# Attention stage: three job banks, one bank for the sums, last maxima in the next step, steps written out

### Which function is being tuned?

```python
q = _heads(x @ Wq + bq); k = _heads(x @ Wk + bk); v = _heads(x @ Wv + bv)
att = jnp.einsum('bhqd,bhkd->bhqk', q, k) * scale
att = jnp.where(causal[None, None], att, -jnp.inf)
y = jnp.einsum('bhqk,bhkd->bhqd', jax.nn.softmax(att, axis=-1), v)
qc = _heads(x @ Wcq + bcq); kc = _heads(cross_input @ Wck + bck); vc = _heads(cross_input @ Wcv + bcv)
attc = jnp.einsum('bhqd,bhkd->bhqk', qc, kc) * scale
y = y + jnp.einsum('bhqk,bhkd->bhqd', jax.nn.softmax(attc, axis=-1), vc)
y = y.transpose(0, 2, 1, 3).reshape(x.shape[0], T, C)
return y @ Wp + bp
```

### What was edited?

The job banks ps_j become three, and the two banks ps_o become one. The sums of a group are issued in two chunks (key tile 0; then key tiles 1, 3 and 2), where there were three. The job n3, which turns the last group's maxima, moves from the last slot of a step to the fourth slot of the next, with its placing. The score blocks are spread over all 42 slots, where they took 40. All 18 steps are written out, where twelve were a loop.

```diff
--- before.py
+++ after.py
@@ -1006,9 +1006,9 @@
 
 UNITS = [(g, c, i) for g in range(NG) for c, n in enumerate((4, 4, 2)) for i in range(n)]
 NU = len(UNITS)
-CHUNKS = [(g, c) for g in range(NG) for c in range(3)]
+CHUNKS = [(g, c) for g in range(NG) for c in range(2)]
 NCH = len(CHUNKS)
-CHUNK_OF = [CHUNKS.index((g, c)) for g, c, _ in UNITS]
+CHUNK_OF = [CHUNKS.index((g, min(c, 1))) for g, c, _ in UNITS]
 LAST_UNIT = [max(u for u in range(NU) if CHUNK_OF[u] == k) for k in range(NCH)]
 
 SCORES = [(g, qt, h0, n) for g in range(NG) for qt, n in enumerate((4, 2, 1, 1)) for h0 in range(g * HG, (g + 1) * HG, n)]
@@ -1018,19 +1018,21 @@
 LAG = 2
 
 
-SLOTS = """c0 c1 kc v0 v1 y0 y1 t0 t1 q0 s0 k0 s1 p0 s2 p1 s3,n0 q1 w0 k1 vc w1 w2 w3,o0 n1,s4 r0 o1 s5 r1
-           s6 - s7 - n2 w4 w5 w6,o2 w7 r2,o3 - r3 - - n3""".split()
+SLOTS = """c0 c1 kc v0,n3 v1 y0 y1 t0 t1 q0 s0 k0 s1 p0 s2 p1 s3,n0 q1 w0 k1 vc w1 w2 w3,o0 n1,s4 r0 o1 s5 r1
+           s6 - s7 - n2 w4 w5 w6,o2 w7 r2,o3 - r3 - - -""".split()
 SLOTS = [[j for j in names.split(",") if j != "-"] for names in SLOTS]
 JOBS = [j for names in SLOTS for j in names]
-BANK = {j: p % 2 for p, j in enumerate(JOBS)}
+BANKS = 3
+BANK = {j: p % BANKS for p, j in enumerate(JOBS)}
 LEAD = [j for j in JOBS if j[0] in "tq" or j in ("k0", "k1")]
 TAIL = [j for j in JOBS if j[0] in "yp"]
-FRONT = [j for j in JOBS if j not in LEAD + TAIL]
-CLASS = {j: name for name, jobs in (("lead", LEAD), ("front", FRONT), ("tail", TAIL)) for j in jobs}
-AHEAD = {"lead": 2, "front": 1, "tail": -1}
-MEMBERS = {"lead": LEAD, "front": FRONT, "tail": TAIL}
-ON_BANK = {kind: [[j for j in jobs if BANK[j] == i] for i in range(2)] for kind, jobs in MEMBERS.items()}
-SCORED_IN = [[s for s in range(NS) if s * (len(SLOTS) - 2) // NS == u] for u in range(len(SLOTS))]
+OWN = ["n3"]
+FRONT = [j for j in JOBS if j not in LEAD + TAIL + OWN]
+MEMBERS = {"lead": LEAD, "front": FRONT, "own": OWN, "tail": TAIL}
+CLASS = {j: name for name, jobs in MEMBERS.items() for j in jobs}
+AHEAD = {"lead": 2, "front": 1, "own": 0, "tail": -1}
+ON_BANK = {kind: [[j for j in jobs if BANK[j] == i] for i in range(BANKS)] for kind, jobs in MEMBERS.items()}
+SCORED_IN = [[s for s in range(NS) if s * len(SLOTS) // NS == u] for u in range(len(SLOTS))]
 HALF = NU // 2
 
 
@@ -1078,8 +1080,8 @@
         r = n.sb("r", [P, QT, D])
         mhalf, lnv, lnr = (n.sb(s, [P, QT]) for s in ("mhalf", "lnv", "lnr"))
         bn, mv = n.sb("bn", [P, QT, 6]), n.sb("mv", [P, QT, 2])
-        ps_j = [n.psum(f"ps_j{i}", [P, 512]) for i in range(2)]
-        ps_o = [n.psum(f"ps_o{i}", [P, 512]) for i in range(2)]
+        ps_j = [n.psum(f"ps_j{i}", [P, 512]) for i in range(BANKS)]
+        ps_o = n.psum("ps_o", [P, 512])
         ps_s = [n.psum(f"ps_s{i}", [P, 512]) for i in range(2)]
         ps_w = [n.psum(f"ps_w{i}", [P, 512]) for i in range(2)]
 
@@ -1090,7 +1092,7 @@
         max_placed = [n.sem(f"max_placed{i}") for i in range(NG)]
         parts_out = [n.sem(f"parts_out{i}") for i in range(2)]
         ready = {kind: n.sem(f"{kind}_ready") for kind in MEMBERS}
-        cleared_on = {kind: [n.sem(f"{kind}_clear{i}") for i in range(2)] for kind in MEMBERS}
+        cleared_on = {kind: [n.sem(f"{kind}_clear{i}") for i in range(BANKS)] for kind in MEMBERS}
         front_ready, tail_ready, lead_ready = ready["front"], ready["tail"], ready["lead"]
         turn_high, q_high, q_mid, q_low = (n.sem(s) for s in ("turn_high", "q_high", "q_mid", "q_low"))
         c_high, kc_parts, kc_low, kc_masked, rdenc_set, vc_half, v_half, mc_set = (
@@ -1144,9 +1146,8 @@
             return not (isinstance(b, int) and b < 0)
 
         def over_steps(eng, step):
-            step(-2, 0)
-            step(-1, 1)
-            over(eng, B, step)
+            for b in range(-2, B):
+                step(b, b % 2)
 
         @block.sync
         def _(sp):
@@ -1206,6 +1207,8 @@
                     load_x(b + 2)
                 if front:
                     stack(b + 1, 1 - par, 1)
+                if shown("n3", b):
+                    place_max(b, par, 3)
                 if lead:
                     store_parts(b + 2, par)
                 if front:
@@ -1223,8 +1226,6 @@
                 if front:
                     place_max(b + 1, 1 - par, 1)
                     place_max(b + 1, 1 - par, 2)
-                if front:
-                    place_max(b + 1, 1 - par, 3)
             over_steps(sp, step)
             for i in range(2):
                 sp.dma_start(fw.xin[i][:], x2_d[i:i + 1].rearrange("o p q d -> (o p) q d")).then_inc(fw.x_loaded[i], 16)
@@ -1241,9 +1242,10 @@
 
             def cleared(names, name, b):
 
-                others = [j for j in names if BANK[j] != BANK[name]]
-                if others:
-                    pe.wait_ge(*clear(others[-1], b))
+                for i in range(BANKS):
+                    own = [j for j in names if BANK[j] == i]
+                    if own:
+                        pe.wait_ge(*clear(own[-1], b))
 
             def job(name, b, npar):
 
@@ -1336,16 +1338,17 @@
 
             def outputs(b, par, k):
                 g, c = CHUNKS[k]
-                first = UNITS.index((g, c, 0))
                 pe.wait_ge(cut, NU * b + LAST_UNIT[k] + 1)
                 if c == 0:
-                    wait(pe, y_set, NG * b + g - 1)
+                    wait(pe, y_set, NG * b + g)
                     pe.wait_ge(*clear("v0", b))
                     pe.wait_ge(*clear("v1", b))
-                for kt in ((0,), (1, 3), (2,))[c]:
+                for kt in ((0,), (1, 3, 2))[c]:
+                    kind = (0, 1, 2, 1)[kt]
+                    first = UNITS.index((g, kind, 0))
                     for j in range(HG):
-                        unit, at0 = ((first + j, 0), (first + j, 0 if kt == 1 else 384), (first + j // 2, 256 * (j % 2)))[c]
-                        mm = pe.matmul(ps_o[g % 2][j * VW:(j + 1) * VW, kt * P:T], val[par][:, kt, g * HG + j, :],
+                        unit, at0 = ((first + j, 0), (first + j, 0 if kt == 1 else 384), (first + j // 2, 256 * (j % 2)))[kind]
+                        mm = pe.matmul(ps_o[j * VW:(j + 1) * VW, kt * P:T], val[par][:, kt, g * HG + j, :],
                                        pt[unit % RING][:, at0:at0 + T - kt * P], start=kt == 0, stop=kt == 2)
                 mm.then_inc(summed, 1)
 
@@ -1353,7 +1356,7 @@
 
                 pe.wait_ge(out_copied, NG * b + g + 1)
                 for q in range(QT):
-                    mm = pe.transpose(ps_o[g % 2][:, q * P:(q + 1) * P], so[:, q * P:(q + 1) * P], ident[:])
+                    mm = pe.transpose(ps_o[:, q * P:(q + 1) * P], so[:, q * P:(q + 1) * P], ident[:])
                 mm.then_inc(out_turned, 1)
 
             def step(b, par):
@@ -1370,8 +1373,8 @@
                         job(name, of_batch(name, b), 1 - par)
                     if back(b) and u - LAG in LAST_UNIT:
                         outputs(b, par, LAST_UNIT.index(u - LAG))
-                    if back(b) and u - 2 * LAG in LAST_UNIT[2::3]:
-                        turn_out(b, LAST_UNIT[2::3].index(u - 2 * LAG))
+                    if back(b) and u - 2 * LAG in LAST_UNIT[1::2]:
+                        turn_out(b, LAST_UNIT[1::2].index(u - 2 * LAG))
                     if shown("c0", b):
                         for s in SCORED_IN[u]:
                             scores(b + 1, 1 - par, s)
@@ -1434,9 +1437,9 @@
 
             def copy_out(b, g):
 
-                act.wait_ge(summed, NCH * b + 3 * (g + 1))
+                act.wait_ge(summed, NCH * b + 2 * (g + 1))
                 wait(act, out_turned, NG * b + g)
-                act.activation(so[:], ps_o[g % 2][:], ACT.Copy).then_inc(out_copied, 1)
+                act.activation(so[:], ps_o[:], ACT.Copy).then_inc(out_copied, 1)
 
             def feed_high(k):
                 act.wait_ge(fw.par_loaded, 160)
@@ -1457,8 +1460,8 @@
                             middle(name, b + 2)
                     if is_last(b) and u in FEED_SLOTS:
                         feed_high(FEED_SLOTS.index(u))
-                    if back(b) and u - LAG in LAST_UNIT[2::3]:
-                        copy_out(b, LAST_UNIT[2::3].index(u - LAG))
+                    if back(b) and u - LAG in LAST_UNIT[1::2]:
+                        copy_out(b, LAST_UNIT[1::2].index(u - LAG))
             over_steps(act, step)
             for name in TAIL:
                 job(name, B - 1)
@@ -1602,6 +1605,7 @@
                     src = bank[:].rearrange("p (q h v) -> p q h v", h=HG, v=VW)
                     if i == 0:
                         wait(dve, tail_ready, at("y1", b - 2))
+                    wait(dve, *(clear(f"r{i - 1}", b) if i else clear("r3", b - 1)))
                     dve.reciprocal(rdenc[:], src[:, :, :, HD]).then_inc(rdenc_set, 1)
                     dve.wait_ge(rdenc_set, NG * b + i + 1)
                     dve.tensor_tensor(y[npar][:, :, i * HG:(i + 1) * HG, :], src[:, :, :, 0:HD],
@@ -1633,7 +1637,7 @@
 
```

(8 more changed lines are left out.)

### Where does the old version spend its time?

The page is one execution under the profiler, slowest core; times in us unless marked ns, Lnnn a source line. Parts: engine busy times, 40 slices in busy tenths (PEclk is TensorE's granted clock), DMA queues, the critical chain, the costliest instruction groups (busy, mean ns, idle before and its releaser), DMA issues. The chain is left out here.

```text
span 2369.2 us, 43729 instructions
## 1 busy us (share of the span) xinstructions
PE 2083.2 (88%) x13056; PEld 1417.3 (60%) x13056; DVE 1555.6 (66%) x2761; ACT 1140.0 (48%) x2247; POOL 879.3 (37%) x1276
## 2 busy tenths in 40 slices
PE   6787958999999957899998989989989999987998
PEld 5665847777777744555555555555555555534554
DVE  6896435655555536677776767767767678743776
ACT  6774233343333322555554545545555555563554
POOL 3444624454444431333333323333333333341222
PEclk9998979999999978999999999999999999997999
DMA  3443021111122225324342432334233434211222
GB/s 108 139 141 125 0 71 63 61 54 71 62 71 71 72 63 99 91 59 96 93 90 58 102 97 73 84 76 96 73 95 65 97 81 102 46 58 41 75 89 71
DMA packets 104512, 188.27 MB, mean 79 GB/s; under 512 B 27800, under 2 KB 77848, under 8 KB 98184
## 3 DMA queue, kind: packets, MB, share of 16 engines
q1 hardware_dynamic: 104328, 185.97, 29.1%
HBM read 110.07 MB, written 58.79 MB: 71 GB/s over the span
## 5 line engine op out<-in xcount | busy, mean ns | idle before, releaser
L1452 ACT ACTIVATE at_pt<-at_ps_w 128x512 f32<-128x512 f32 x640 | 373.9, 597 | 270.6 <-PE at_ps_w L1333 265.8
L1679 DVE TENSOR_REDUCE at_mneg<-at_ps_s 128x1 f32<-128x384 f32 (+3 forms) x704 | 437.0, 635 | 93.2 <-PE at_ps_s L1322 91.1
L1535 POOL TENSOR_SCALAR_AFFINE_SELECT at_pt<-at_pt 128x256 f32<-128x256 f32 (+1 forms) x640 | 231.7, 366 | 590.6 <-ACT at_pt L1452 586.9
L1321 PE MATMUL at_ps_s<-at_ks,at_qs 96*128 96x128 bf16 (+3 forms) x1024 | 263.5, 309 | 21.5 <-DMA at_ks<-parts_d 12.7
L1333 PE MATMUL at_ps_w<-at_qs,at_ks 97*128 97x512 bf16 (+3 forms) x1024 | 246.0, 303 | 20.2 <-issue 16.5
L856 POOL TENSOR_TENSOR ml_m_lo<-ml_m,ml_m_hi 112x512 fp32r<-112x512 f32 x96 | 132.2, 1378 | 251.2 <-ACT ml_m_hi L784 251.1
L1321 PEld LDWEIGHTS at_ps_s<-at_ks,at_qs 96*128 96x128 bf16 x1024 | 85.1, 100 | 213.7 <-issue 98.7
L803 ACT ACTIVATE ml_gl<-ml_ps_g 112x512 f32<-112x512 f32 x96 | 57.4, 598 | 275.7 <-PE ml_ps_u L125 275.7
L1348 PE MATMUL at_ps_o<-at_pt,at_val 128*32 128x512 f32 (+3 forms) x2048 | 180.2, 447 | 4.3 <-POOL at_pt L1535 4.3
L1322 PE MATMUL at_ps_s<-at_mask,at_ident 128*128 128x128 bf16 (+2 forms) x704 | 174.7, 248 | 0.0
L1491 POOL TENSOR_TENSOR at_parts<-at_rest,at_parts 128x512 bf16<-128x512 f32 x64 | 74.8, 1169 | 210.8 <-ACT at_parts L1433 210.8
(11 more groups left out here) (235 smaller groups left out, 5712.6 us busy)
## 6 DMA issues: line engine op xcount, KB each, us to landing
parts_d<-at_parts SPq DMA_DIRECT2D x64, 384.0 KB, 2.5
at_ks<-parts_d SPq DMA_DIRECT2D x192, 128.0 KB, 7.5
at_qs<-parts_d SPq DMA_DIRECT2D x32, 384.0 KB, 5.4
pj_xin<-in_x SPq DMA_DIRECT2D x16, 512.0 KB, 5.1
gate_d<-pj_zc SPq DMA_DIRECT2D x16, 512.0 KB, 2.6
xv_all<-pj_turned_xv SPq DMA_DIRECT2D x16, 512.0 KB, 4.1
ml_turned_y<-xv_all SPq DMA_DIRECT2D x16, 512.0 KB, 3.4
ml_x<-gate_d SPq DMA_DIRECT2D x16, 512.0 KB, 4.3
```

Of the source, the lines that this page charges most:

```text
L1321: pe.matmul(out[:, i, :], qs[par][0:ROWS, h, toks], ks[par][0:ROWS, h, 0:(qt + 1) * P], start=i == 0, stop=False)
L1452: act.activation(pt[u % RING][:], ps_w[u % 2][:], ACT.Exp, scale=SCALE).then_inc(exped, 1)
L1535: pool.affine_select(out=diag, in_=diag, compare_op=ALU.is_ge, fill=0.0, base=0, pattern=pattern, channel_multiplier=-1).then_inc(cut, 1)
L1679: dve.tensor_reduce(mneg[:, g, h0 % HG:h0 % HG + count, qt], view_score(ps_s[s % 2], qt, count), AX_X, ALU.max, negate=True).then_inc(maxe ...
```

### How fast was the old version?

| | before |
|---|---|
| median of three runs | 2374.67 us (2373.68 to 2375.11) |
| profiled execution, its own time | 2370.92 us |
| its span | 2369.2 us |
| PE busy over the span | 2083.2 us (88%) |
| DVE busy over the span | 1555.6 us (66%) |
| ACT busy over the span | 1140.0 us (48%) |
| POOL busy over the span | 879.3 us (37%) |
| instructions | 43729 |

### What was predicted before the run?

TensorE was taken to bound the attention stage. Waits of 51 us between 1100 and 2000 us plus 11 us elsewhere made 62 us off; with 12 us given back it forecast 2325 us, range 2300 to 2355.

### Faster or slower?

Run time went down by 2.3%.

| | before | after |
|---|---|---|
| median | 2374.18 us (2372.28 to 2375.11) | 2318.33 us (2313.56 to 2319.49) |
| profiled execution, its own time | 2370.92 us | 2313.56 us |
| its span | 2369.2 us | 2311.8 us |

The ratio is 0.9767, 95% interval 0.9748 to 0.9786: 55.9 us off, where 49.7 were forecast (2325 from the 2374.67 us known then).

A forecast was written before the change was run, and what follows sets the result against it.

The forecast's parts named there:

- 12 given back: Attention stage: 12 us returned from the saving for waits on the single sum bank and for score maxima on VectorE.
- the last maxima and the scores: Attention steps: transposes of maxima wait 11.3 us for the last reduction; moving n3 leaves that reduction three slots.
- TensorE bounds the stage: Attention stage, two looped steps: TensorE busy 141.13 of 154.00 us at clock 0.97, VectorE only 112.43.
- The job q1 waits for the reader of s3's bank only because the two share a bank: Between 1100 and 2000 us: q1 waits 23.2 us for s3's sd on VectorE; three banks end the sharing.
- The turn of the loop costs its visible stops, 16.5 us in five turns: Loop turns between 1100 and 2000 us: five stops with no releaser, 16.5 us, go when steps are written out.
- Moving n3, the job that turns the last group's maxima, saves its wait, and nothing else comes with the maxima: Last group's maxima: n3 in the next step's fourth slot removes an 11.3 us wait for the last reduction.
- One bank for sums costs some of its 0.8 us of spare time: Sums after the previous group's division: 0.8 us are spare with one bank; closer steps eat some of it.
- VectorE's queue takes some of the freed time back: VectorE, 73% busy and in order, turns part of the freed time into score-maxima waits; within the 12 us given back.
- The slower outcome that the prediction thought strongest: Single sum bank: all 64 first chunks wait some 1.2 us, 77 us against 62, giving 2390 us; slower 0.06.

### Why was the prediction nearly right, and where it failed?

The main cause of the measured 55.9 us is the third job bank. Put on top of the steps written out, three job banks (with one bank for the sums) took the kernel from 2351.66 to 2302.64 us, 49 us (53 by the ratios to the kernel before); with two job banks and two sum banks put back into the full change it took 2376.18 us, 58 us more than the change. The steps written out are the second cause, 20 us by themselves. The prediction of 2325 us was 7 us from the measured 2318.33, and that is partly luck, since it came out of terms whose errors cancel: for the banks it had 31 us less 12 given back, and 49 were measured; for the last maxima and the scores it had 15 us off, and with both put back the kernel was 8 to 11 us faster than the change.

**TensorE bounds the stage: right.** All gains and losses came with TensorE's waits or its clock. VectorE's busy time hardly moved (112.43 us in two steps before, 113.19 after).

**The job q1 waits for the reader of s3's bank only because the two share a bank: right in mechanism, too small in size.** The prediction gave it 23.2 us in twelve steps, some 31 with the other steps, and 49 were measured with the banks. The wait was indeed gone from the trace. What was missed is that other jobs waited for their banks too. With two banks the jobs v0, k1, s6 and t1 started 0.52, 0.36, 0.38 and 0.18 us later than with three, 1.4 us in each of the eleven middle steps, and the table of waits shows hardly anything of it: most of such a wait lies under the record of the matmul before and counts as busy. In sixteen steps, by an estimate from these figures, that is 23 us, against 18 missing; new waits of the scores took some back.

The clock added less. In the kernel before, around one q1:

```profile
1519.00:1521.70 2.70, 0.85 (x7) 0.35 (x4) 2.67 (x10) 1.05 (x3) 1.90 (x4) 1.00 0.00 0
1521.70:1523.30 1.60, 1.52 (x6) 1.05 (x6) 0.49 (x2) 0.00 (x0) 0.09 (x1) 0.97 0.00 0
1523.30:1526.50 3.20, 3.20 (x14) 2.38 (x14) 2.11 (x4) 2.01 (x4) 0.62 (x1) 0.50 0.00 0
1526.50:1530.00 3.50, 3.50 (x28) 1.94 (x27) 3.48 (x6) 1.99 (x5) 1.42 (x3) 0.99 0.33 112
```

(These are stretches in us, with the busy time of TensorE, its weight loads, VectorE, ScalarE and GpSimd, then TensorE's granted clock and DMA.) After a stop of 1.9 us TensorE ran 3.2 us at 0.50, the lower of its two levels, 1.2 instead of 2.4 GHz. Transposes of sd took up to 422 ns in the middle steps of this kernel, where the median was 273, and at most 301 ns in those of the kernel with three banks. Of the stops of q1 between 1100 and 2000 us only three of twelve were followed by this, with the steps written out three too, and with three banks it came not once there. With the steps written out these three stretches were some 10 us together, and at half the pace they cost about 5 us. The Trainium skill, in "TensorE: Matmul & The Clock Gate", section "HAM oscillation — how this bites in real kernels", says of a kernel with waits for DMA that TensorE is throttled in such a wait and starts its next block of matmuls cold. Here the waits are for VectorE, and the trace agrees for three of the twelve, with 0.50 behind them; behind the other nine the granted clock stayed at 1.00.

**The turn of the loop costs its visible stops, 16.5 us in five turns: nearly right for the kernel before, and wrong for the changed one.** Writing the steps out alone took the kernel before from 2372.03 to 2351.66 us, 20 us with an interval of 13 to 26. But with the loop put back into the changed kernel it took 2362.35 us, 44 more, since a turn then stood 6.7 to 8.1 us instead of 3.0 to 3.7. So the parts don't add: with the loop kept, the rest of the change was worth 10 us (2372.03 to 2362.35), and with the steps written out too it was worth 33 (2351.66 to 2318.33). The Trainium skill, in "Runtime: NRT & Kernel Launch", section "Instruction fetch mechanics", says that a taken branch to a target outside the loaded window stops an engine while the page is fetched by DMA. The trace agrees: each of the five stops has packets of DMA queues of the kind "instruction", and TensorE starts again within 1.0 us of the last. In the kernel before they started 0.4 to 0.9 us into the stop, and in the changed kernel with the loop, where a reload of queries and keys filled the DMA engines, 3.4 to 4.0 us into it.

**Moving n3, the job that turns the last group's maxima, saves its wait, and nothing else comes with the maxima: the step that failed.** With the scores left in 42 of the 44 slots, n3's wait of 0.9 us a step did go when n3 was moved, but eleven middle steps went only from 795.3 to 789.7 us, 0.5 us a step, as other waits of TensorE grew: the turns of sums, in no row before, now waited 4.0 us for their copy between 1100 and 2000 us. By the ratios of the whole kernels it is 12 us, with intervals that nearly touch. And the prediction took the other half of the edit, the scores spread over all slots, as free. It moved group 2's last score block from slot 30 to slot 32, next to the job n2 that needs its maximum; n2 then stood 1.38 us in each step. With the scores alone put back the kernel took 2300.29 us, 18 less than the change, and eleven middle steps 12.4 us less. In the total this loss was hidden by what the banks gave beyond the forecast. Going through the four n jobs with the slot formula would have shown it ahead of the run.

**One bank for sums costs some of its 0.8 us of spare time: wrong.** It cost nothing that shows, though no run changed it alone. No trace with one bank has the sums waiting for the division among TensorE's waits of the middle steps; the division left the bank 1.3 us ahead in the changed kernel. The slower outcome that the prediction thought strongest, all 64 first chunks waiting 1.2 us for the single bank, didn't happen.

**VectorE's queue takes some of the freed time back: right.** The scores' wait for the reductions, in no row of TensorE's waits between 1100 and 2000 us before, was 6.0 us there with the steps written out, 14.8 us with three banks too, and 19.9 us in the full change. It grew by 8.8 us as the banks were changed, and that is part of why the banks gave 49 us and not more.

The merged chunks, two instead of three, brought no gain: with them the kernel without n3's move and the spread took 2307.53 us, without them 2302.64, and the scores' wait for the reductions was 22.9 us instead of 14.8. The kernel with three banks, three chunks, n3 moved and the scores in 42 slots was not run.

### What carries over to other kernels?

When an in-order engine fills banks in turn, look at which job sits one turn back: a wait for a reader of a bank is a matter of counting banks. Count them for every job, not only for the one with a long row among the waits: compare how long after the matmul before it each job starts, as a short wait hides under that matmul's record and counts as busy. When work is spread more evenly over slots, check for every consumer how many slots its last producer now stands ahead; an even spread that looks free moved one producer next to its consumer and cost a third of the gain. Measure a loop's price again after each other change, because what falls on the turn decides it.

### What did the hardware show that was not expected?

A turn of the loop stopped TensorE 3.0 to 3.7 us where the DMA engines had been idle before it, and 6.7 to 8.1 us where 73 to 81% of their time was taken by a reload. In every such stop DMA queues of the kind "instruction" moved three or four packets, and TensorE started within 1.0 us of the end of the last.

After some stops, of 1.9 us (three of twelve), 3.7 and 7.6 us, TensorE ran some 3 to 6 us at a granted clock of 0.50, and matmuls of 512 columns whose records last 0.38 us had 0.63. A part of the stop is then paid a second time.

The bf16 matmul of 512 columns ahead of a job has a record of 0.38 us, and the job's first matmul started 0.03 us after that one's start where it waited for nothing; so a wait of up to 0.35 us there leaves no idle time in the trace.
